# Expert tiles weighted by gathered router scores and added into two token sums by accumulating scatters

## The edit

Rows of xn in memory get 32 more columns, the token's scores, so a gathered row brings them. In the expert stage VectorE multiplies h = up x silu by the score of the tile's expert, which it picks with an index read into a register. The result of a tile isn't stored in slot order: an indirect DMA of GpSimd adds its rows to one of two token sums in memory, even tiles to one, odd tiles to the other. The sums begin as the shared result and as x. Empty slots go to 128 spare rows. A scatter waits for the scatter of the tile two before it. xg and y have four buffers, and GpSimd's program is unrolled in full. In routing the extraction of the six weights goes, in the dense stage the addition of x; in attention the gathers and weighted additions go, and each half batch loads the two sums and adds them.

```diff
-    shared.xn_dram = dram("xn_dram", [T, D])
-    shared.slots_y = dram("slots_y_dram", [SLOT_TILES * P, D])
-    shared.shared_y = dram("shared_y_dram", [T, D])
+    shared.xn_dram = dram("xn_dram", [T, D + E])
+    shared.sums = [dram(f"sum{i}_dram", [T + P, D]) for i in range(2)]
...
-            sp.dma_start(shared.xn_dram.rearrange("(t p) n -> p t n", p=P), x[:]).then_inc(xn_stored, 16)
+            sp.dma_start(shared.xn_dram[:, 0:D].rearrange("(t p) n -> p t n", p=P), x[:]).then_inc(xn_stored, 16)
             sp.wait_ge(xn_stored, 16)
+            sp.dma_start(shared.sums[1][0:T, :].rearrange("(p a) n -> p (a n)", p=P),
+                         A["x"].rearrange("(p a) n -> p (a n)", p=P)).then_inc(shared.x_copied, 16)
+            sp.wait_ge(sig_done, 1)
+            sp.dma_start(shared.xn_dram[:, D:D + E].rearrange("(t p) e -> p t e", p=P), scores[:]).then_inc(shared.scores_stored, 16)
...
-            for j in range(TOPK):
-                ins = dve.tensor_tensor(wide[:, j], onehot[:, j], scores[:], ALU.mult)
-            link(ins)
-            link(dve.tensor_reduce(topw[:].rearrange("p t j -> p j t"), wide, AX.X, ALU.add))
...
-                sp.wait_ge(y_summed, t + 1)
-                sp.dma_start(shared.shared_y[bass.ts(t, P), :], yout[:, b, :]).then_inc(y_stored[b], 16)
+                sp.wait_ge(y_ready, t + 1)
+                sp.dma_start(shared.sums[0][bass.ts(t, P), :], yout[:, b, :]).then_inc(y_stored[b], 16)
...
-            def add_x(t, c, g):
-                b, pair = c % 2, c // 2
-                pool.wait_ge(y_ready, t + 1)
-                pool.sem_inc(waited, 1)
-                pool.wait_ge(xres_in[b], 16 * (2 * g + pair) + 16)
-                pool.sem_inc(waited, 1)
-                pool.tensor_tensor(yout[:, b, :], yout[:, b, :], xres[:, b, :], ALU.add).then_inc(y_summed, 1)
...
-            dve.tensor_copy(shared.slot_token[:], psList[:, 0:P])
+            dve.tensor_scalar(shared.slot_token[:], psList[:, 0:P], -1.0, 0.0, ALU.add, ALU.max)
+            dve.wait_ge(part3, NT)
+            dve.tensor_scalar(rest[:, 0:P], psList[:, 0:P], 0.5, shared.spare_row[:], ALU.is_lt, ALU.mult).then_inc(spare_found, 1)
+            dve.wait_ge(spare_found, 1)
+            dve.scalar_tensor_tensor(out=shared.slot_row[:], in0=psList[:, 0:P], scalar=-1.0, in1=rest[:, 0:P], op0=ALU.add, op1=ALU.add)
...
-        xg = sb("xg", [P, 2, D])
+        xg = sb("xg", [P, UNROLL, D + E])
         xT = sb("exT", [P, 2, KD, P])
         silu = sb("esilu", [P, 2, M])
         h = sb("eh", [P, 2, M])
         hT = sb("ehT", [MH, 2, 2, P])
-        y = sb("ey", [P, 2, D])
-        token = sb("token", [P, 2], U32)
-        token_ready, waited = sem("token_ready"), sem("ewaited")
-        x_in = [sem(f"ex_in{i}") for i in range(2)]
-        y_stored = [sem(f"ey_stored{i}") for i in range(2)]
+        y = sb("ey", [P, UNROLL, D])
+        x_in = [sem(f"ex_in{i}") for i in range(UNROLL)]
+        y_added = [sem(f"ey_added{i}") for i in range(2)]
...
-            def store(j, b):
-                sp.wait_ge(y_copied, j + 1)
-                sp.dma_start(shared.slots_y[bass.ts(j, P), :], y[:, b, :]).then_inc(y_stored[b], 16)
-
-            store(0, 0)
-
-            loads = [(half, pair) for half in range(KD) for pair in operand_loads(shared.qk_parts, shared.q_first, shared.k_first, 0, half)]
-            for j, (half, (dst, src)) in enumerate(loads):
-                sp.dma_start(dst, src).then_inc(shared.qk_in[0][half], 16)
-                store(j + 1, (j + 1) % 2)
-            with sp.Fori(len(loads) // 2, N // 2) as i:
-                store(2 * i + 1, 1)
-                store(2 * i + 2, 0)
-            sp.wait_ge(y_stored[0], 16 * ((N + 1) // 2))
-            sp.wait_ge(y_stored[1], 16 * (N // 2))
+            for half in range(KD):
+                for dst, src in operand_loads(shared.qk_parts, shared.q_first, shared.k_first, 0, half):
+                    sp.dma_start(dst, src).then_inc(shared.qk_in[0][half], 16)
 
         @block.gpsimd
         def _(pool):
-            def load(j, b, use):
-
-                wait(pool, x_in[b], 16 * use)
-                pool.sem_inc(waited, 1)
-                pool.tensor_copy(token[:, b:b + 1], slot_token[:, bass.ds(j, 1)]).then_inc(token_ready, 1)
-                pool.wait_ge(token_ready, j + 1)
-                pool.sem_inc(waited, 1)
-                wait(pool, xt_done, j - 1)
-                pool.sem_inc(waited, 1)
-                pool.indirect_dma_start(out=xg[:, b, :], out_offset=None, in_=shared.xn_dram,
-                                        in_offset=bass.IndirectOffsetOnAxis(ap=token[:, b:b + 1], axis=0)).then_inc(x_in[b], 16)
-
-            for j in range(3):
-                load(j, j % 2, j // 2)
-            with pool.Fori(1, N // 2) as i:
-                load(2 * i + 1, 1, i)
-                load(2 * i + 2, 0, i + 1)
+            def gather(j):
+                wait(pool, h_ready, j - UNROLL + 1)
+                pool.indirect_dma_start(out=xg[:, j % UNROLL, :], out_offset=None, in_=shared.xn_dram,
+                                        in_offset=bass.IndirectOffsetOnAxis(ap=slot_token[:, j:j + 1], axis=0)).then_inc(x_in[j % UNROLL], 16)
+
+            def add(j):
+
+                pool.wait_ge(y_copied, j + 1)
+                wait(pool, y_added[j % 2], 16 * (j // 2))
+                pool.indirect_dma_start(out=sums[j % 2], out_offset=bass.IndirectOffsetOnAxis(ap=slot_row[:, j:j + 1], axis=0),
+                                        in_=y[:, j % UNROLL, :], in_offset=None, compute_op=ALU.add).then_inc(y_added[j % 2], 16)
+
+            for j in range(2):
+                gather(j)
+            for s in range(N + 4):
+                if s + 2 < N:
+                    gather(s + 2)
+                if s >= 4:
+                    add(s - 4)
+            pool.wait_ge(y_added[0], 16 * ((N + 1) // 2))
+            pool.wait_ge(y_added[1], 16 * (N // 2))
...
+                dve.scalar_tensor_tensor(out=h[:, b, :], in0=psGU[b][:, M:2 * M],
+                                         scalar=xg[:, c % UNROLL, D:D + E][:, bass.ds(e, 1)], in1=silu[:, b, :],
+                                         op0=ALU.mult, op1=ALU.mult).then_inc(h_ready, 1)
+
+            def copy_y(j, b, c, use):
                 dve.wait_ge(y_done, j + 1)
-                wait(dve, y_stored[b], 16 * use)
-                dve.tensor_copy(y[:, b, :], psY[b][:, 0:D]).then_inc(y_copied, 1)
+
+                wait(dve, y_added[b], 32 * use - 16 if c % UNROLL < 2 else 32 * use)
+                dve.tensor_copy(y[:, c % UNROLL, :], psY[b][:, 0:D]).then_inc(y_copied, 1)
...
+                    gated(s - 1, 1 - b, c - 1, expert(c - 1))
+                if inside(s):
+                    dve.reg_load(number[c % 2], tile_expert[0:1, bass.ds(s, 1)])
...
-        gath = sb("gath", [P, 2, TOPK, D])
-        base = sb("base", [P, 2, D])
-        acc = sb("acc", [P, 2 * TPB, D])
-        idx = sb("cidx", [P, 2, TOPK], U32)
+        base = sb("base", [P, 2, 2, 2 * D])
+        acc = sb("acc", [P, 4, 2 * D])
...
-            def load_base(t):
-                wait(sp, combined, t - 1)
-                sp.dma_start(base[:, t % 2, :], shared.shared_y[t * P:(t + 1) * P, :]).then_inc(base_in[t % 2], 16)
+            def load_base(n):
+                wait(sp, combined, n - 1)
+                for i in range(2):
+                    sp.dma_start(base[:, n % 2, i, :].rearrange("p (c n) -> p c n", c=2),
+                                 shared.sums[i][2 * P * n:2 * P * (n + 1), :].rearrange("(c p) n -> p c n", p=P)).then_inc(base_in[n % 2], 16)
...
-                wait(pool, combined, t - 1)
-                pool.sem_inc(cwaited, 1)
-                pool.tensor_copy(idx[:, b, :], slot[:, bass.ds(t, 1), :].rearrange("p a j -> p (a j)")).then_inc(cidx_ready, 1)
-                pool.wait_ge(cidx_ready, t + 1)
-                pool.sem_inc(cwaited, 1)
-                for j in range(TOPK):
-                    pool.indirect_dma_start(out=gath[:, b, j, :], out_offset=None, in_=shared.slots_y,
-                                            in_offset=bass.IndirectOffsetOnAxis(ap=idx[:, b, j:j + 1], axis=0)).then_inc(gathered[b], 16)
                 if r == 0:
                     pool.wait_ge(v_in[s], 16)
                 wait(pool, pv_done, t - 1)
...
-            def add_experts(t, j):
-
-                a = acc[:, t % (2 * TPB), :]
-                if j == 0:
-                    dve.wait_ge(base_in[t % 2], 16 * (t // 2 + 1))
-                    dve.wait_ge(gathered[t % 2], 16 * TOPK * (t // 2 + 1))
-
-                    if t % TPB == 0 and t >= 2 * TPB:
-                        dve.wait_ge(stored, 32 * (t // TPB - 1))
-                else:
-                    dve.wait_ge(combine, n_combine[0])
-                ins = dve.scalar_tensor_tensor(out=a, in0=gath[:, t % 2, j, :], scalar=topw[:, t, j:j + 1],
```

(106 more changed lines are left out.)

## The program it belongs to

```python
xn = layernorm(x)
scores = sigmoid(xn @ w_router)                  # T x 32
topk_idx = top 6 of (scores + corr_bias), from the best 4 of 8 groups
combine[t, topk_idx] = scores[t, topk_idx]       # 0 elsewhere
eo = einsum('etm,emh->eth', silu(g) * u, down_w) # g, u = xn @ gate_w, xn @ up_w of expert e
routed = einsum('te,eth->th', combine, eo)
shared = silu(xn @ sh_gate_w) * (xn @ sh_up_w) @ sh_down_w
out = x + causal_attention(xn, 16 heads of 16, rope) + routed + shared
```

## Baseline

| | before |
|---|---|
| median of 3 runs | 758.61 us |
| the profiled execution, its own time | 762.75 us |
| its span | 760.9 us |
| mean granted TensorE clock | 0.948 |
| PE, DVE, ACT, POOL busy | 675.3, 446.7, 282.8, 359.8 us |
| gather of one tile's rows, GpSimd's part | 127 of 976 ns |
| the same from issue to landing, median | 2.8 us |
| store of one tile's result, from issue to landing, median | 1.7 us |
| last step of the extraction of weights in routing (L480, VectorE) | 3356 ns |

### One profiled run, no edit

The page is one execution under the profiler, slowest core; times in us unless marked ns, Lnnn a source line. Parts: engine busy times, 40 slices in busy tenths (PEclk is TensorE's granted clock), DMA queues, the critical chain, the costliest instruction groups (busy, mean ns, idle before and its releaser), DMA issues. The chain is left out here.

```text
span 760.9 us, 15197 instructions
## 1 busy us (share of the span) xinstructions
PE 675.3 (89%) x3844; PEld 459.8 (60%) x3846; DVE 446.7 (59%) x1028; ACT 282.8 (37%) x611; POOL 359.8 (47%) x545
## 2 busy tenths in 40 slices
PE   4999788881999999999999999996769799889986
PEld 4744465551777777777777777773435365455543
DVE  6599687771344444444444444445858778778641
ACT  2332465654222222222222222220236455445660
POOL 1033699995444444444444444424235463454620
PEclk9999899995899999999999999996779999999997
DMA  7575488984355433333333332433995897793320
GB/s 235 165 144 107 145 232 263 263 252 130 118 158 156 132 107 102 104 103 103 103 104 104 103 107 96 95 89 110 123 141 123 146 163 142 144 189 88 101 63 28
DMA packets 87972, 102.37 MB, mean 135 GB/s; under 512 B 10895, under 2 KB 77423, under 8 KB 87935
## 3 DMA queue, kind: packets, MB, share of 16 engines
q1 hardware_dynamic: 75058, 70.60, 36.9%
q0 software_dynamic: 10704, 29.24, 15.8%
q10 hardware_dynamic: 2176, 2.10, 0.9%
HBM read 70.33 MB, written 31.52 MB: 134 GB/s over the span
## 5 line engine op out<-in xcount | busy, mean ns | idle before, releaser
L852 POOL DMA_INDIRECT xg<-xn_dram,token x127 | 123.9, 976 | 161.9 <-PE bank L867 159.1
L874 PE MATMUL bank<-w_gu,exT 128*128 x508 | 174.6, 467 | 0.0
L890 PE MATMUL bank<-w_dn,ehT 88*128 x508 | 130.8, 379 | 1.1 <-ACT ehT L923 1.1
L948 DVE TENSOR_TENSOR eh<-bank,esilu 128x176 f32<-128x176 f32 x127 | 43.4, 342 | 142.7 <-ACT esilu L928 142.7
L1308 DVE TENSOR_REDUCE mx<-bank 128x1 f32<-128x512 f32 (+3 forms) x176 | 107.9, 633 | 20.6 <-PE bank L1137 19.9
L890 PEld LDWEIGHTS bank<-w_dn,ehT 88*128 88x128 f32 x508 | 96.2, 190 | 35.0 <-issue 1.5
L1108 POOL DMA_INDIRECT gath<-slots_y_dram,cidx x96 | 92.3, 962 | 37.4 <-issue 24.4
L874 PEld LDWEIGHTS bank<-w_gu,exT 128*128 128x128 f32 x508 | 88.9, 195 | 27.5 <-issue 1.0
L1255 ACT ACTIVATE pt<-bank 128x512 f32<-128x512 f32 x128 | 75.8, 597 | 65.5 <-PE bank L1158 55.5
L928 ACT ACTIVATE esilu<-bank 128x176 f32<-128x176 f32 x127 | 40.3, 318 | 134.9 <-PE bank L874 134.9
L923 ACT ACTIVATE ehT<-bank 88x256 f32<-88x256 f32 x127 | 48.3, 380 | 102.3 <-PE bank L883 102.3
(11 more groups left out here) (148 smaller groups left out, 967.1 us busy)
## 6 DMA issues: line engine op xcount, KB each, us to landing
slots_y_dram<-ey SPq DMA_DIRECT2D x127, 128.0 KB, 1.7
qk_parts_dram<-front SPq DMA_DIRECT2D x24, 256.0 KB, 2.7
front<-qk_parts_dram SPq DMA_DIRECT2D x48, 128.0 KB, 3.4
w_dn<-in_down_w_dram SPq DMA_DIRECT2D x4, 1408.0 KB
w_gu<-in_gate_w_dram SPq DMA_DIRECT2D x16, 352.0 KB, 4.0
w_gu<-in_up_w_dram SPq DMA_DIRECT2D x16, 352.0 KB, 4.4
q_second<-qk_parts_dram SPq DMA_DIRECT2D x24, 128.0 KB, 7.4
k_second<-qk_parts_dram SPq DMA_DIRECT2D x24, 128.0 KB, 8.4
```

The costliest lines, as they stand in the source:

```text
L852: pool.indirect_dma_start(out=xg[:, b, :], out_offset=None, in_=shared.xn_dram, in_offset=bass.IndirectOffsetOnAxis(ap=token[:, b:b + 1], ...
L874: mm = pe.matmul(psGU[b][:, 0:2 * M].rearrange("p (g m) -> p g m", g=2), xT[:, b, k, :], w_gu[:, :, bass.ds(e, 1), k, :].rearrange("p g e ...
L890: mm = pe.matmul(psY[b][:, 0:D], hT[:, b, k, :], w_dn[:, bass.ds(e, 1), k, :].rearrange("p e n -> p (e n)"), start=(k == 0), stop=(k == 1))
```

## Measured

Change in run time: +8.6%.

The changed kernel takes 826.45 us, the median of 4 runs (824.99 to 827.76); the kernel before took 760.21 us, the median of 4 runs beside it. The ratio is 1.086 (95% interval 1.080 to 1.092): slower by 8.6%.

What follows compares the result with a forecast made beforehand. Bounds by stage: TensorE in the experts, GpSimd nearest in the dense stage, a chain of transfer waits in attention. Gains 20 (attention) + 6 (dense) + 5 (routing) - 3 (last scatter) = 28; 758.6 - 28 = 731 us, range 712 to 775.

Steps and rivals of the forecast that it cites:

- the price of the expert stage: Expert stage: GpSimd's two indirect transfers a tile take about 2.0 us, under TensorE's 2.50; nothing counted.
- The named way to the slow side: Expert stage: a scatter needing 5.8 us to land adds 51 us, about 782; slower by over 1% had chance 0.20.
- The rest of the sum: Terms outside the expert stage's tiles: attention 20 us, dense stage 6, routing 5, minus 3 before attention.
- Ahead of the experts: Dense stage: 16 GpSimd additions go, 6 us gained; routing: the weight extraction goes, 5 us gained.
- in attention 19.5: Attention: 96 gathers and 96 multiply-adds go, 8 additions and 16 larger loads come; 20 us gained.
- the drain of the last scatters: End of the expert stage: the last accumulating scatter must land before attention; 3 us lost.
- the 28 of the sum: Whole kernel: total gain in us, 20 + 6 + 5 - 3.
- VectorE's scaled product with its register load: Expert stage: the product gets a scalar operand and a register load, with over 1 us free; nothing counted.

## Afterwards

### Why the prediction was wrong

The prediction was 731 us and faster; the kernel takes 826 and is slower. The main cause, shown by moving one of GpSimd's transfers away: GpSimd now issues a gather and an adding scatter for each tile and needs 3.19 us for the two, more than TensorE's 2.50 us. With the loads of q and k spread out, the kernel takes 808.8 us; with the gather then replaced by a load from another engine 723.9 us (one run), with the scatter replaced instead by another engine's plain store 722.7 us, and TensorE is without a gap in 200 us of the stage in both.

- **The step that failed** was the price of the expert stage. The prediction had GpSimd issue two transfers a tile in about 2.0 us, 0.97 each, under TensorE's 2.50, and so counted nothing there. It priced the adding scatter like a gather and left out what lies between two issues. Measured, the scatter takes 1.59 us, the gather 0.99, and a gap of 0.30 us lies ahead of each: 3.19 us in place of 2.0. The 119 tiles from the eighth gather to the last go from 2.55 to 3.19 us each, 76 us together.
- **The gap was there to be read.** GpSimd's timeline in attention of the kernel before shows gathers issued one behind the other:

```profile
623.15 0.95 POOL L1108 DMA_INDIRECT gath<-slots_y_dram,cidx  x1 [0.30 <-issue]
...
624.40 0.95 POOL L1108 DMA_INDIRECT gath<-slots_y_dram,cidx  x1 [0.30 <-issue]
```

  They start 1.25 us apart with 0.95 us of work each, so 0.30 lies between them. Two gathers with gaps are already 2.5 us, all of TensorE's tile.
- **It took both omissions.** With the addition left out of the scatter, a pair took 2.57 us with its gaps, the same 119 tiles 306.8 us in place of 379.5 (303.5 before), and the kernel 751.5 us (one run). So the gaps alone, beside a scatter as cheap as a gather, cost about 3 us. The dearer scatter alone would have cost as little: 1.59 + 0.99 without gaps is 2.58 us, an estimate by the sum. Together they are 0.7 us over TensorE's tile. The kernel without the addition still lets out all loads of q and k at once; less the 17.6 us that spreading them gave, it would take about 734 us, an estimate, close to the forecast. Of the 95 us between forecast and result, the addition thus accounts for 75 (751.5 against 826.5) and the loads (below) for about 18.
- **The extra 0.6 us comes from the addition**, not from scattering: without it the same scatter took 0.99 us, with 48 packets instead of 144. The Trainium skill, "DMA: Bandwidth & Descriptors", section "Anatomy of one DMA — SWDGE (gpsimd) path", counts descriptor generation as "small, variable" beside a fixed cost that is mostly the wait for the write to land. The trace disagrees for this pattern: each adding scatter keeps GpSimd busy for 1.59 us, against 3.8 from issue to landing; the landing overlaps with the next tiles, and the issue paces the kernel.
- **The named way to the slow side was the wrong one.** The prediction gave a slower kernel a chance of 0.20. As the strongest way to it, it named a scatter that lands later than the 5.0 us left by its wait for the scatter before last, with 782 us for that case. The scatter lands in 3.8 us, and where that wait does hold it up, at the end of the stage, it starts 4.4 to 4.6 us after the one before last. With only scatters on GpSimd the stage ran at 2.50 us a tile with that wait in place. So the measured side was named, but with another mechanism and too small a size.
- **A second cost was missed**: the 24 loads of q and k, one to a tile before, now go out at once when the expert stage starts. They hold up the first gathers: one took up to 14.0 us to land, against a longest of 4.0 before. With the loads spread again the kernel took 808.8 us in place of 826.5, and the ratio to the kernel before went from 1.086 to 1.058. The prediction had no term for this.
- **The rest of the sum held, partly by luck.** Ahead of the experts 15.6 us were gained (11 counted), in attention 19.5 (20 counted), and the drain of the last scatters cost 7.1 (3 counted). That the three make the 28 of the sum is luck: the first and the last were each about 4 off, and they cancel. In attention, the changed kernel and its four variants, which all have that stage alike, took 221.1 to 224.5 us where the kernel before took 240.6, so the gain is 16 to 19.5 us; the granted clock was 0.90 in the one of 224.5, as before the change, and 0.93 in the one of 221.1. The drain does come from the scatters: from the last gather to attention it took 15.9 us before, 23.0 after, 20.6 with scatters that don't add and 16.6 with plain stores. VectorE's scaled product with its register load, 401 ns in place of 342, cost no time, as predicted: with a plain store in place of the scatter TensorE had no gap in 200 us of the stage.

What stays open: why the adding scatter has three times the packets, and what GpSimd does in the 0.30 us between two issues. Neither was tried. No run took the gathers and multiply-adds alone out of attention, so that this is what gave the gain there is argued from the stage's length, not shown. The same holds for the split of the 15.6 us ahead of the experts between the weights no longer extracted, the addition no longer made and its loads.

### What to carry to other kernels

When an engine gets a second job per step, add up its whole period, with the gap between two issues, and compare that with the step; a first job that waits patiently for its turn hides how little room is left. A new kind of transfer has two prices, the issuing engine's time and the landing: a deep buffer hides the second. The first stopped pacing the tiles here when another engine took one of the transfers; with the cheaper scatter, without its addition, what was left of it was about 3 us. The Trainium skill, "DMA: Bandwidth & Descriptors", section "Rules for kernel authors", says that an accumulating DMA is to be issued from GpSimd; no run here tried another engine for it. If it has to stay, what else GpSimd issues in a tile must fit beside it: here 2.50 - 1.59 - 0.30 leaves 0.6 us, and the gather needs 1.29 with its gap.

Loads that aren't needed until the next stage should be let out one at a time beside small, urgent gathers: 24 of them at once cost 17.6 of 826.5 us here.

### What the runs showed of the hardware that was not expected

An indirect scatter of 128 rows of 1 KB takes 0.99 us of GpSimd when it only writes and 1.59 us when it adds; packets go from 48 to 144, and issue to landing from 2.4 to 3.8 us. Between two indirect transfers issued one behind the other, with nothing held up by a wait, lie 0.30 us: in the changed kernel 237 times of 237 between 201 and 581 us. The additions load the DMA engines: from 250 to 450 us the share is 0.54 at 88 GB/s with them, and 0.36 at 108 GB/s when the same scatters only write. At 0.67, with the rows loaded by SyncE beside adding scatters, TensorE still wasn't held up.
